# New orders on GpSimd and TensorE, and the second expert's rows taken by ScalarE, in a gated attention block with experts

### What does this kernel compute?

```python
x = x + tanh(g_xattn[0]) * L0_xattn(layernorm(x), ctx, ctx, mask)
x = x + tanh(g_ffn[0])   * L0_ffn(layernorm(x), U1, V1, b1, U2, V2, b2)        # low rank, gelu
x = x + tanh(g_xattn[1]) * L1_xattn(layernorm(x), ctx, Wq, Wk, Wv, Wo, ..., 16)  # 16 heads, strided keys
x = x + tanh(g_ffn[1])   * L1_ffn(layernorm(x), ...)

def L1_ffn(x):                      # a post-norm encoder layer
    y1 = ln(x + mha(x))             # 4 heads over the 32 sequences
    return ln(y1 + moe(y1))         # 8 experts

def moe(x):                         # top 1, capacity S / 8 rows for each expert
    gates = softmax(x @ wg); idx = argmax(gates)
    loc = position of the row among the rows of its expert
    keep = loc < cap
    return where(keep, gate * ((x @ w1[idx] + b1[idx]) @ w2[idx] + b2[idx]), 0)
```

### What was edited?

POOL's list gets waits for `norm_ready` of a group ahead of its masks, bias adds and zeroing, and their order is changed. The second group's key blocks are shared by ScalarE and VectorE as those of groups 2 and 3 were. The last product of expert weights (`wc_half(3, ...)`) and its transposes use other banks and stand ahead of the first head values; ScalarE takes it before its last exp. Two experts instead of four stand between the logits, and two instead of one behind them. For groups 1 to 3 ScalarE takes expert 1's rows, times the kept flag, into `second` (in `kmT`), and POOL adds them to the sum. Half of the last store's issues move to ScalarE's queue.

```diff
-JOB_BANK = (5, 4, 7, 4, 7, 5, 7, 5, 5, 4, 5, 3, 2, 3)
+JOB_BANK = (5, 4, 7, 4, 7, 5, 7, 5, 5, 4, 5, 0, 1, 2)
+FIRST = (1, 2, 2, 2)
...
-    return 2 * (g * (E - 1) + e - 1) + half + 1
+    return 2 * (sum(E - FIRST[i] for i in range(g)) + e - FIRST[g]) + half + 1
...
-        kept0 = sb("kept0", [P, T])
+        kept0 = sb("kept0", [P, T, 2])
+        second = kmT[:, :].rearrange("p (t n) -> p t n", n=D)
...
@@ sync
-                for k in range(4):
+                for k in range(4 if g < G - 1 else 2):
                     sp.dma_start(ov[k][:, grp(g), :], ...).then_inc(stored, 16)
@@ gpsimd
             add_b2(0)
             rsqrt(B, 1)
+            pool.wait_ge(norm_ready[B], 2)
+            add_b2(1)
             rsqrt(B, 2)
+            pool.wait_ge(norm_ready[B], 3)
+            mask_heads(kmT, J_KT, 2)
             rsqrt(B, 3)
+            pool.wait_ge(norm_ready[B], 4)
+            add_b2(2)
             rsqrt(C, 0)
-            mask_heads(kmT, J_KT, 2)
-            mask_heads(kmT, J_KT, 3)
-            add_b2(1)
-            add_b2(2)
+            pool.wait_ge(norm_ready[C], 1)
             add_b2(3)
             rsqrt(C, 1)
+            mask_heads(kmT, J_KT, 3)
             mask_heads(vmT, J_VT, 2)
             rsqrt(C, 2)
             pool.wait_ge(low_out_filled, G)
+            pool.wait_ge(norm_ready[C], 3)
             zero_keys(0)
-            zero_keys(1)
             rsqrt(C, 3)
+            pool.wait_ge(norm_ready[C], 4)
...
-            zero_keys(2)
-            zero_keys(3)
+            zero_keys(1)
             mask_heads(vmT, J_VT, 3)
             rsqrt(SA, 0)
+            pool.wait_ge(norm_ready[SA], 1)
+            zero_keys(2)
             rsqrt(SA, 1)
+            pool.wait_ge(norm_ready[SA], 2)
+            zero_keys(3)
             rsqrt(SA, 2)
...
+            def join(g):
+                pool.wait_ge(opened, g + 1)
+                pool.wait_ge(second_ready, g)
+                nc.gpsimd.tensor_tensor(acc[:, grp(g), :], acc[:, grp(g), :], second[:, grp(g), :],
+                                        ALU.add).then_inc(joined, 1)
+            join(1)
             rsqrt_shift(LN2, 0)
             for g in range(G - 1):
+                if g + 2 < G:
+                    join(g + 2)
...
@@ scalar
-                for h in range(H1 if g < 2 else 2):
+                for h in range(H1 if g == 0 else 2):
...
             exp_d(2)
+            take_wc(3)
             exp_d(3)
             take_heads(0)
-            take_wc(3)
...
+            def second_rows(g):
+                act.wait_ge(expert_filled, g * E + 2)
+                for t in tiles(g):
+                    ins = nc.scalar.activation(second[:, t, :], ps[:, RING[(g * E + 1) % len(RING)],
+                                                                   t % TG * P:(t % TG + 1) * P], ACT.Copy,
+                                               scale=kept0[:, t, 1:2])
+                ins.then_inc(second_ready, 1)
...
             open_sum(1)
+            second_rows(1)
             for g in range(G - 1):
                 normalise(LN2, g, xr, hat)
                 if g + 2 < G:
                     open_sum(g + 2)
+                    second_rows(g + 2)
+            act.wait_ge(last_res_ready, 1)
+            for k in (2, 3):
+                nc.scalar.dma_start(ov[k][:, grp(G - 1), :], ...).then_inc(stored, 16)
@@ tensor
             pe.wait_ge(kd_ready, 2)
+            pe.wait_ge(kd_half_ready, 1)
             keys_d(2)
...
+            pe.wait_ge(sd_shifted, 1)
+            wc_half(3, 0)
+            wc_half(3, 1)
+            head_values(0)
             pe.wait_ge(sd_shifted, G)
-            wc_half(3, 0)
-            head_values(0)
-            wc_half(3, 1)
             back_job(0)
+            back_job(1)
             head_values(1)
             output_rows(0)
-            back_job(1)
             head_values(2)
+            pe.wait_ge(prep_taken, J_BACK + 1)
             output_rows(1)
             head_values(3)
+            pe.wait_ge(prep_taken, J_BACK + 2)
             output_rows(2)
             hat_transposes(0)
-            pe.wait_ge(prep_taken, J_BACK + 2)
             output_rows(3)
...
-            expert(0)
             logits(0)
             hat_transposes(1)
-            expert(1)
+            expert(0)
             logits(1)
             hat_transposes(2)
-            expert(2)
+            expert(1)
+            hat_transposes(3)
             logits(2)
-            hat_transposes(3)
-            expert(3)
             logits(3).then_inc(lg_filled, 1)
...
-            expert(4)
+            expert(2)
+            expert(3)
...
-            for i in range(5, G * E):
+            for i in range(4, G * E):
@@ vector
+            take_key_blocks(1)
             take_key_blocks(2)
...
-            nc.vector.tensor_copy(kept0[:, :], kept[:, :, 0]).then_inc(kept0_ready, 1)
+            nc.vector.tensor_copy(kept0[:, :, :], kept[:, :, 0:2]).then_inc(kept0_ready, 1)
...
-                if e == 1:
-                    dve.wait_ge(opened, g + 1)
+                if e == FIRST[g]:
+                    dve.wait_ge(*((joined, g) if g > 0 else (opened, 1)))
...
-                if i % E > 0:
+                if i % E >= FIRST[i // E]:
                     select(i)
```

More of the change, by code:

```diff
@@ L196, in program @@
         stored = sem("stored")
+        second_ready, joined = sem("second_ready"), sem("joined")
         x3_stored, x3_back = sem("x3_stored"), sem("x3_back")
@@ L256, in program @@
         op_rows = ps[:, 0:G, :].rearrange("p g (t n) -> p (g t) n", n=D)
+        ov = out.rearrange("l (j k) d -> k l j d", k=4)
         def seqs(buf, j):
@@ L277, in _ @@
         def _(sp):
-            ov = out.rearrange("l (j k) d -> k l j d", k=4)
             rv = x3_rows.rearrange("l (j k) d -> k l j d", k=4)
@@ L726, in open_sum @@
                                                                 t % TG * P:(t % TG + 1) * P], ACT.Copy,
-                                               scale=kept0[:, t:t + 1])
+                                               scale=kept0[:, t, 0:1])
                 ins.then_inc(opened, 1)
+            def second_rows(g):
[5 more added lines that the diff above has]
+                ins.then_inc(second_ready, 1)
             open_sum(0)
@@ L737, in _ @@
                     open_sum(g + 2)
+                    second_rows(g + 2)
+            act.wait_ge(last_res_ready, 1)
+            for k in (2, 3):
+                nc.scalar.dma_start(ov[k][:, grp(G - 1), :], res[L * k:L * k + L, grp(G - 1), :]).then_inc(stored, 16)
         @block.tensor
@@ L1014, in _ @@
             pe.wait_ge(kd_ready, 3)
-            pe.wait_ge(kd_half_ready, 1)
+            pe.wait_ge(kd_half_ready, 2)
             keys_d(3)
@@ L1030, in _ @@
             pe.wait_ge(kd_ready, G)
-            pe.wait_ge(kd_half_ready, 2)
+            pe.wait_ge(kd_half_ready, 3)
             def head_scores(g):
@@ L1090, in expert @@
                     pe.wait_ge(opened, before // E + 1)
+                elif before > E and before % E == 1:
+                    pe.wait_ge(second_ready, before // E)
                 elif before >= 0:
@@ L1499, in select @@
                 dve.wait_ge(expert_filled, i + 1)
-                if e == 1:
-                    dve.wait_ge(opened, g + 1)
+                if e == FIRST[g]:
+                    dve.wait_ge(*((joined, g) if g > 0 else (opened, 1)))
                 for half in range(2):
-                    if e > 1:
+                    if e > FIRST[g]:
                         dve.wait_ge(selected, selected_by(g, e - 1, half))
@@ L1523, in _ @@
             for i in range(G * E):
-                if i % E > 0:
+                if i % E >= FIRST[i // E]:
                     select(i)
-                elif i > 0:
+                elif i > 0 and i % E == 0:
                     finish_sum(i // E - 1)
```

### Where does the old version spend its time?

The page is one execution under the profiler, slowest core; times in us unless marked ns, Lnnn a source line. Parts: engine busy times, 40 slices in busy tenths (PEclk is TensorE's granted clock), DMA queues, the critical chain, the costliest instruction groups (busy, mean ns, idle before and its releaser), DMA issues.

```text
span 175.4 us, 3572 instructions
## 1 busy us (share of the span) xinstructions
PE 143.7 (82%) x1271; PEld 102.8 (59%) x1271; DVE 141.4 (81%) x489; ACT 85.0 (48%) x182; POOL 80.3 (46%) x99
## 2 busy tenths in 40 slices
PE   0399999899699668979869938999997999999800
PEld 0155555353444435656636937889996779797800
DVE  0899999877949999999956899399806998979791
ACT  3046889554556622338599443869235023232300
POOL 3408872224964658502275089334860020262940
PEclk9999999999999999999999997899999999999975
DMA  3999991000000001001356000000000000011132
GB/s 98 290 381 313 430 389 49 0 0 4 0 2 0 4 0 56 4 22 42 92 139 129 6 4 0 0 4 0 4 0 0 0 0 7 0 26 37 28 92 60
DMA packets 10355, 11.88 MB, mean 68 GB/s; under 512 B 1209, under 2 KB 8257, under 8 KB 10081
## 3 DMA queue, kind: packets, MB, share of 16 engines
q1 hardware_dynamic: 10050, 11.65, 20.9%
q10 hardware_dynamic: 288, 0.01, 0.1%
HBM read 9.56 MB, written 2.10 MB: 66 GB/s over the span
## 4 chain that ended last, share of the span: by engine, by line
PE 44%; DVE 33%; issue 6%; POOL 6%; ACT 4%; DMA 3%; SPq 1%; DVEq 0%; POOLq 0%; ACTq 0%
PE ps L742 38%; DVE xn L1204 11%; DVE stats L1192 4%; PE ps L750 4%; DMA wT<-in_xattn_w 3%; POOL rstd L354 2%; DVE mv L1196 2%; DVE xT L1440 2%; DVE vo L1261 2%; ACT xT L589 2%; POOL xn L481 1%; POOL ctxv L480 1%; ACT hT L579 1%; DVE veps L1199 1%; DVE x L1254 1%
## 5 line engine op out<-in xcount | busy, mean ns | idle before, releaser
L354 POOL TENSOR_TENSOR rstd<-veps,minus_half 128x4 f32<-128x4 f32 x19 | 19.5, 1032 | 41.8 <-DVE veps L1199 41.7
L742 PE MATMUL ps<-wc,ctxT 128*128 128x128 f32 x256 | 30.6, 276 | 0.8 <-ACT vmT L725 0.8
L742 PEld LDWEIGHTS ps<-wc,ctxT 128*128 128x128 f32 x256 | 29.5, 192 | 1.1 <-issue 1.0
L1204 DVE TENSOR_SCALAR xn<-x,mv,rstd 128x128 f32<-128x128 f32 x64 | 27.1, 536 | 2.7 <-POOL rstd L354 2.2
L1506 DVE COPY_PREDICATED vmT<-kept,ps 128x256 f32<-128x256 int16 x56 | 20.4, 439 | 3.9 <-PE ps L742 1.6
L1192 DVE BATCH_NORM_STATS2 stats<-x 128x6 f32<-128x128 f32 x80 | 17.4, 281 | 5.2 <-DMA x<-in_x 4.5
L360 POOL TENSOR_TENSOR rstd<-veps,minus_half 128x4 f32<-128x4 f32 x5 | 5.2, 1033 | 31.6 <-DVE veps L1199 31.6
L742 PE MATMUL ps<-xT,w1c 128*128 128x512 f32 x32 | 16.8, 618 | 0.0
L742 PE MATMUL ps<-ctxT,wT 128*128 128x512 f32 x16 | 10.3, 746 | 7.3 <-DMA wT<-in_xattn_w 7.3
L750 PE MATMUL ps<-ident,xn 128*128 128x128 f32 x64 | 10.7, 291 | 6.6 <-DVE xn L1204 6.4
L750 PEld LDWEIGHTS ps<-ident,xn 128*128 128x128 f32 x64 | 7.4, 145 | 13.6 <-DVE xn L1204 11.1
(11 more groups left out here) (158 smaller groups left out, 308.7 us busy)
## 6 DMA issues: line engine op xcount, KB each, us to landing
w1T<-in_w1b SPq DMA_DIRECT2D x1, 2064.0 KB, 12.1
w2s<-in_w SPq DMA_DIRECT2D x1, 2048.0 KB, 16.6
x<-in_x SPq DMA_DIRECT2D x4, 256.0 KB, 5.1
ctxT<-in_ctx_cols SPq DMA_DIRECT2D x4, 256.0 KB, 6.6
ctxv<-in_ctx SPq DMA_DIRECT2D x4, 256.0 KB, 7.1
x_rows<-x SPq DMA_DIRECT2D x4, 256.0 KB, 2.3
x<-x_rows SPq DMA_DIRECT2D x4, 256.0 KB, 4.7
out<-xn SPq DMA_DIRECT2D x16, 64.0 KB, 1.8
```

The costliest lines, as they stand in the source:

```text
L354: nc.gpsimd.tensor_tensor(rstd[:, grp(g)], veps[:, grp(g)], minus_half[:, :], ALU.pow).then_inc(rstd_ready[s], 1)
L742: return nc.tensor.matmul(o, lhsT, rhs, start=start, stop=stop)
L1204: ins = nc.vector.tensor_scalar(dst[:, t, :], src[:, t, :], mv[:, t, 0:1], rstd[:, t:t + 1], ALU.subtract, ALU.mult)
```

### What were the times without the change?

| what | value |
|---|---|
| time, median of 2 | 177.12 us (175.5 to 178.74) |
| the profiled execution: its time, its span | 177.2 us, 175.4 us |
| busy: PE, DVE, ACT, POOL | 143.7, 141.4, 85.0, 80.3 us |
| DVE busy, 40 to 60 / 60 to 75 / 75 to 90 us | 16.02 of 20 / 14.62 of 15 / 14.39 of 15 us |
| POOL busy, the same stretches | 14.22 / 8.45 / 3.90 us |
| PE busy, 135 to 145 / 145 to 155 / 155 to 165 us | 9.20 / 10.00 / 10.00 us |
| DVE busy, the same stretches | 8.92 / 8.49 / 8.77 us |
| chain that ended last: PE, DVE, POOL, ACT | 44%, 33%, 6%, 4% of the span |
| select (DVE L1506) | 56 instructions, 431 to 450 ns each |
| normalise on DVE (L1204), SBUF to SBUF | 64 instructions, 329 / 342 / 1909 ns least / median / most |

### What happened to the run time?

The kernel now needs 2.6% less time.

| | before | changed |
|---|---|---|
| time, median | 178.67 us (175.5 to 179.53, 10 runs) | 171.01 us (170.39 to 172.24, 11 runs) |
| ratio, with 95% interval | | 0.9737 (0.9685 to 0.9789) |
| profiled execution: time, span | 177.2, 175.4 us | 171.01, 169.2 us |
| busy: PE, DVE, ACT, POOL | 143.7, 141.4, 85.0, 80.3 us | 142.5, 136.1, 87.3, 83.9 us |
| normalise on DVE, SBUF to SBUF, 64 instructions | 27.1 us, mean 536 ns | 18.9 us, mean 360 ns |

The kernel before spreads over 4 us, and the ratio is taken with its fastest runs alone (175.5 to 176.86 us), so it is closer to 1 than the ratio of the medians (0.957). In a later comparison, where the kernel before gave 177.37 to 179.46 us, the same changed kernel had 171.24 us and a ratio of 0.9569 (0.951 to 0.9628).

The account below looks back on a forecast made before the run. VectorE was taken to bound the kernel between 40 and 90 us, its layer norms feeding the transposes. The sum was 177.1 - 6 - 2 - 1 - 0.2, about 168 us, with 164 to 172.5 in 8 of 10.

Parts of the forecast that it names:

- The stall of VectorE behind POOL (GpSimd): Between 40 and 90 us: normalises slowed by POOL's work, stalls of 3.9, 3.1 and 1.4 us; 6 of 8.4 us counted.
- the new waits as free of cost: Between 40 and 90 us: POOL, idle for much of this stretch, fits the held-back work beside statistics and residuals.
- The rival that the prediction named: Held-back POOL work comes before the next norm's rsqrt each time: about 176 us, not faster; chance within 2% 0.06.
- The head attention: Both halves of the weights' product fill TensorE's 3.57 us gap; head values start about 2.5 us earlier, 2 us net.
- ScalarE's exp and VectorE's transposes: Head attention: ScalarE's fourth exp and VectorE's two late transposes cost back some of the 2.5 us, leaving 2 us.
- The experts: Expert part: two experts instead of four before the logits, more filling the waits for choice and opened sum: 1 us.
- The second expert's rows as nearly nothing: Expert part: two 0.44 us selects saved in three groups bring nearly nothing; TensorE's 8.20 us chain has no gap.
- The split store: End of the kernel: the split last store brings 0.2 us.

### Why was the prediction right in its direction and wrong in its size?

**What happened.** The kernel fell from 178.7 to 171.0 us in the medians, 0.9737 of the kernel before by its fastest runs (0.9569 in a second comparison). The main cause is GpSimd's new list with its waits for finished norms: with the old list put back alone the kernel took 175.4 us instead of 171.0, and four normalise instructions took 4.96 us again instead of 1.12; the new list alone, in the kernel before, took 176.4 us where the kernel before took 179.2. Next comes the new order of the head attention (with the old order put back alone: 174.1 us, of which the traces give 1.7 us to the order). The new order of the experts on TensorE and the split last store had no run of their own; their shares below are read from the two traces. The copies on ScalarE and additions on GpSimd, which took the second expert's rows from VectorE, gave nothing (without them: 171.4 us).

**The stall of VectorE behind POOL (GpSimd), counted as 8.4 us and put down as 6: the stall was right, and 5.6 us came by 75 us of the span.** In three stretches between 42 and 68 us POOL ran masks and additions or memsets back to back. Beside masks and additions VectorE's normalises alternated with them at POOL's pace, 1.30 us each instead of 0.34; beside the memsets single ones took up to 1.91 us. The Trainium skill has this rule in "SBUF — State Buffer", section "Who interferes with whom": VectorE's two-port forms, which `tensor_scalar` can take, and GpSimd's instructions exclude each other for the whole of an instruction. The traces agree for `tensor_scalar` from SBUF to SBUF: 4.97 us against 1.12 for the same four, and 1.22 us against 0.17 for a 128x4 addition beside one of the new joins. POOL paid little here: its memsets took 1.90 us each beside normalises and 1.81 without. Not all of a stall was on the path. The first cost 3.9 us on VectorE, but TensorE's transposes behind it came only 1.8 us earlier without it (45.95 against 47.77 us), since TensorE had the low-rank layer's products to do until then.

**The step that failed: the new waits as free of cost, with 6 us carried to the end.** The prediction said that POOL was idle for much of this stretch, so the held-back work fits. It fits in POOL's time, but not ahead of the next writer of its buffer. The last of four memsets now waited for the fourth norm's second normalise and ended at 77.93 us; ScalarE, which writes the key blocks into that buffer, sat idle 2.54 us, and the attention behind it came late. Of the 5.6 us, 2.7 were left at 88 us. With that memset moved to stand right behind the third, its wait dropped and nothing else changed, the kernel took 169.1 us instead of 171.0, and the eight products at 88.41 us started at 86.07. That is 2.3 us of the missing 3.3 in one wait. The rival that the prediction named (no gain at all, since the held-back work would stand in front of the next norm's rsqrt, its power of -0.5 on GpSimd, each time) was close and wrong in its place: in this stretch no rsqrt came later behind its statistics than before; the work delayed the buffer's next writer. Sharing the second key blocks between ScalarE and VectorE, which the prediction gave no price, cost another 0.5 to 0.7 us, as traces of kernels with and without it show: TensorE waits 0.90 us for VectorE's share, which stands behind eight normalises. So the term of 6 us measured 2.7.

**The head attention, put down as 2 us: 1.3 in the trace, 1.7 by the run with the old order put back.** ScalarE's first heads gained 2.5 us more, as forecast. Then 1.2 us went, and not to ScalarE's exp and VectorE's transposes as forecast: TensorE's clock was at half in the stretch in which the output rows are made. Windows of the changed kernel (the third number from the end is the granted clock, 1.00 at full speed):

```profile
106.00:108.00 2.00, 1.38 (x34) 1.29 (x35) 1.81 (x5) 1.22 (x3) 2.00 (x2) 0.99 0.00 0
108.00:110.00 2.00, 2.00 (x11) 2.00 (x11) 1.35 (x2) 1.80 (x3) 0.26 (x1) 0.50 0.00 0
110.00:112.00 2.00, 2.00 (x36) 1.55 (x34) 1.44 (x9) 0.00 (x0) 0.00 (x0) 0.65 0.03 8
```

The transposes into the output took 1.06 us there and 0.60 in the next group. With the memset moved ahead, and the same head order, the clock stayed at 1.00 over the heads, and the third heads followed the first by 7.0 us (101.39 to 108.41) instead of 8.4 (103.73 to 112.09):

```profile
106.00:108.00 2.00, 1.80 (x37) 1.59 (x40) 1.92 (x7) 1.46 (x3) 0.00 (x0) 1.00 0.00 0
124.00:126.00 2.00, 2.00 (x23) 1.94 (x23) 0.57 (x3) 0.00 (x0) 0.00 (x0) 0.50 0.00 0
```

There the fall came 15 us later, in the expert part (second row), so in sum nothing was saved by it.

**The experts, put down as 1 us: 1.5.** Two experts fewer ahead of the logits brought their maximum 2.0 us forward, and moving them behind cost 0.5, since they fill waits. This is read from the two traces; no run changed this order alone.

**The second expert's rows as nearly nothing: right.** TensorE needs 8.20 us for 66 records of products with these rows on VectorE or off it, and it was busy without a gap. With the rows given back to VectorE the kernel took 171.4 us against 171.0.

**The split store, put down as 0.2 us: 0.7** from the last result to the end of the span.

In sum 2.7 + 1.3 + 1.5 + 0.7 = 6.2 us between the two traces, against the 9.2 forecast: the list fell short by 3.3 and the head attention by 0.7, and the experts and the store brought 0.5 each more than they were priced at. The forecast 168 us stood 3 us under the measured 171.0, which its range (164 to 172.5) still held.

### What carries over to other kernels?

Where VectorE's SBUF to SBUF `tensor_scalar` is on the path and stretched to the length of GpSimd's instructions, hold GpSimd's work back with a wait and let it run beside statistics or reads of PSUM, which kept their length beside it here (statistics of four tiles 0.87 us beside a memset, selects 0.43 to 0.45 beside the joins). Then follow each held-back item to its next reader or writer, not only to GpSimd's next job: the fourfold memset was cheap until the last quarter ended 2.5 us after it was needed. An engine's selects taken away are worth what the chain says, and with TensorE busy without a gap that is zero.

### What did the runs show of the hardware that was not expected?

The granted clock of TensorE falls to half (0.50, 1.2 GHz) for a few microseconds in every one of these executions, but where it falls moves with small shifts of the order. In the kernel before it fell at about 107.6 us, behind an idle gap of 3.57 us; with GpSimd's new list alone at about 103.1 us, within such a gap; in the changed kernel at about 108 us, behind a wait of 2.31 us for ScalarE; with one memset moved, over the heads not at all, though TensorE stood idle from 102 to 104 us there too, and at about 124 us instead. One such stretch costs 1.2 to 1.5 us where TensorE is on the path (the 40 records at 103.66 us took 4.12 us, and 2.79 where only part of them was hit). The spread of one kernel's runs goes partly with the clock: with the old head order put back the mean granted clock was 0.952, 0.971, 0.959 and 0.953 in four runs, with 174.9, 172.98, 173.29 and 175.02 us. But with GpSimd's new list alone the run at 0.952 took 176.09 us and three at 0.967 took 176.4, so the mean does not tell what a stretch costs. What decides where it falls was not isolated here. The Trainium skill describes the gate in "TensorE: Matmul & The Clock Gate", section "What's actually happening", as two levels that follow how busy TensorE has been; the windows agree with two levels: the ones in between hold both, as 0.63 from 107.5 to 108 us of the kernel before does, with 1.00 up to 107.6 us and 0.50 from 107.65 on.
